# First values and moves out of PSUM of a delta-rule recurrence, put on ScalarE instead of VectorE

### What is the reference?

```python
log_alpha = -jnp.exp(A_log)[None, None, :, None] * jax.nn.softplus(g_raw + dt_bias.reshape(H, DK))
...
M = jnp.tril(M, k=-1)
kexp = kg * jnp.exp(Gg)[:, :, :, None, :]
rhs = (vg - jnp.einsum('bhtid,bhdv->bhtiv', kexp, S)).reshape(b, h, C * Rr, dv)
u = jax.scipy.linalg.solve_triangular(M, rhs, lower=True, unit_diagonal=True)
...
o_intra = jnp.einsum('bhtsm,bhsmv->bhtv', attn, u)
o = SCALE * (o_inter + o_intra)
S_new = jnp.exp(glast)[..., None] * S + jnp.einsum('bhtid,bhtiv->bhdv', kdec, u)
```

### What was edited?

- Inverse: `first` moved two bands of rows of bank 4 to Ys, one on each engine; one ScalarE instruction now moves all 128 rows (bank 4 is set to zero once at the start, so that the rows between hold numbers). The negated move to Zc and the copy to Y4 go from VectorE to ScalarE.
- Recurrence: the first Rs of each sequence (V times a length) and the first S (a negated move out of PSUM) go to ScalarE; the others stay.
- Softplus: the part max(x + bias, 0) becomes a Relu on ScalarE.
- The semaphores are renamed and recounted for it.
- The lists of calls of all four engines, and the tables of banks and `acc` tiles, are laid out anew, and the seam between two passes lies elsewhere: the recurrence's steps 3 to 5 stand at the head of the next pass. ScalarE's list has a fourth table preload, at its head.

The core of the diff:

```diff
@@ -1017,6 +1019,14 @@
                     w.wait_ge(a_decay, nth(s, 3, 1))
                     act(r, r, ACT.Ln, bias=one_c).then_inc(a_decay, 1)
 
+            def above(s):
+                if not 0 <= s < NS:
+                    return
+                h = s % H
+                w.wait_ge(a_decay, nth(s, 3, 0))
+                w.wait_ge(v_C, every(s - 1, 1))
+                act(sp_t[:, :], bank[bank_use["decay", 0, s][0]][:, :], ACT.Relu, bias=dtb[:, h:h + 1]).then_inc(a_relu, 1)
+
             def square(s):
                 if not 0 <= s < NS:
...
                 if not 0 <= s < NS:
                     return
                 w.wait_ge(p_inv[0], nth(s, 2, hb))
-                act(Ys[96:128, :, :].rearrange("p n c -> p (n c)"), bank[4][96:128, 0:256], ACT.Copy).then_inc(a_Ys, 1)
+                act(Ys[:, :, :].rearrange("p n c -> p (n c)"), bank[4][:, 0:256], ACT.Copy).then_inc(a_Ys, 1)
 
             def second(s, hb):
                 if not 0 <= s < NS:
                     return
                 w.wait_ge(p_inv[1], nth(s, 2, hb))
+                w.wait_ge(v_Ztc, every(s, 1))
                 n = slice(8 * hb, 8 * hb + 8)
                 pv = bank[4][:, 256:512].rearrange("p (n c) -> p n c", n=8)
+                act(Zc[32:64, n, 0:32], pv[32:64], ACT.Copy, scale=-1.0).then_inc(a_W, 1)
                 act(Ztf[0:32, n, 32:64], pv[0:32], ACT.Copy, scale=-1.0).then_inc(a_W, 1)
                 act(Ztf[64:96, n, 96:128], pv[64:96], ACT.Copy, scale=-1.0).then_inc(a_W, 1)
+
+            def third(s, hb):
+                if not 0 <= s < NS:
+                    return
+                w.wait_ge(p_inv[2], nth(s, 2, hb))
+                act(Y4[64:128, :, :].rearrange("p n c -> p (n c)"), bank[4][64:128, :], ACT.Copy).then_inc(a_Y4, 1)
 
             def fourth(s, hb):
                 if not 0 <= s < NS:
@@ -1136,6 +1154,21 @@
                 w.wait_ge(p_inv[3], nth(s, 2, hb))
                 act(Ztf[0:64, 8 * hb:8 * hb + 8, 64:128], bank[4][0:64, :].rearrange("p (n c) -> p n c", n=8),
                     ACT.Copy, scale=-1.0).then_inc(a_Z, 1)
+
+            def rhs(s, hb, c):
+                if not 0 <= s < NS:
+                    return
+                u = 8 * hb + c
+                w.wait_ge(a_vt, every(s, 4))
+                w.wait_ge(v_knT, every(s, 1))
+                w.wait_ge(p_sol, nth(s - 1, 16, 14 + hb))
+                act(Rs[:, hb, :], V[:, s % 2, u, :], ACT.Copy, scale=knT[:, s % 2, u:u + 1]).then_inc(a_Rs, 1)
+
+            def update(s, hb, c):
+                if not 0 <= s < NS:
+                    return
+                w.wait_ge(p_upd, nth(s, 14, 2 * c + hb))
+                act(S[:, hb, 1, :], bank[5 + hb][:, 2 * P:3 * P], ACT.Copy, scale=-1.0).then_inc(a_S, 1)
 
             def solve(s, hb, c):
                 if not 0 <= s < NS:
...
@@ -1165,86 +1198,94 @@
             act(posA[:, :], alog, ACT.Exp).then_inc(s_posa, 1)
             act(hbg[:, :], bg2, ACT.Copy, scale=0.5).then_inc(s_posa, 1)
             w.wait_ge(s_posa, 2)
-            w.wait_ge(s_zero, 7)
+            w.wait_ge(s_zero, 8)
             for p in range(-1, NS + 3):
+                solve(p - 3, 1, 2)
+                e.preload_act_table_set("natural_log_exp_and_others")
+                factors(p - 1, 3)
+                solve(p - 3, 0, 3)
+                turned(p - 2, 2)
+                silu_k(p, 0)
+                silu_k(p, 1)
+                tap_k(p, 2)
+                solve(p - 3, 1, 3)
                 turned(p - 2, 3)
-                tap_k(p, 3)
+                solve(p - 3, 0, 4)
+                e.preload_act_table_set("natural_log_exp_and_others")
+                length(p - 2, 1)
+                factors(p - 1, 4)
+                solve(p - 3, 1, 4)
+                tap_v(p - 1, 0)
+                factors(p - 1, 5)
+                solve(p - 3, 0, 5)
                 solve(p - 3, 1, 5)
+                solve(p - 3, 0, 6)
+                decay(p, 0)
+                solve(p - 3, 1, 6)
+                above(p)
+                decay(p, 1)
                 silu_k(p, 2)
                 tap_v(p - 1, 1)
-                solve(p - 3, 0, 6)
-                solve(p - 3, 1, 6)
-                silu_k(p, 3)
-                decay(p, 0)
                 solve(p - 3, 0, 7)
+                silu_v(p - 1, 0)
                 solve(p - 3, 1, 7)
-                silu_v(p - 1, 0)
+                tap_k(p, 3)
                 out_square(p - 3)
                 e.preload_act_table_set("natural_log_exp_and_others")
-                length(p - 2, 1)
+                decay(p, 2)
                 out_root(p - 3, 0)
                 out_root(p - 3, 1)
                 keep(p - 1, 0)
                 tap_k(p, 4)
-                decay(p, 1)
-                decay(p, 2)
+                keep(p - 1, 1)
+                silu_k(p, 3)
+                silu_v(p - 1, 1)
                 gate_out(p - 1)
-                silu_k(p, 4)
-                keep(p - 1, 1)
-                silu_v(p - 1, 1)
+                turned_v(p - 2, 0)
                 shift(p - 2)
                 place(p - 2, 0)
                 place(p - 2, 1)
                 place(p - 2, 2)
                 place(p - 2, 3)
                 tap_v(p - 1, 2)
+                silu_k(p, 4)
+                tap_v(p - 1, 3)
                 first(p - 2, 0)
-                turned_v(p - 2, 0)
+                square(p)
+                second(p - 2, 0)
                 turned_v(p - 2, 1)
+                third(p - 2, 0)
+                turned_v(p - 2, 2)
                 turned(p - 1, 0)
-                second(p - 2, 0)
-                turned_v(p - 2, 2)
+                fourth(p - 2, 0)
                 keep(p - 1, 2)
-                square(p)
-                tap_v(p - 1, 3)
-                fourth(p - 2, 0)
+                turned_v(p - 2, 3)
                 silu_v(p - 1, 2)
-                turned_v(p - 2, 3)
                 first(p - 2, 1)
+                rhs(p - 2, 0, 0)
+                silu_v(p - 1, 3)
                 e.preload_act_table_set("natural_log_exp_and_others")
                 root(p, 0)
+                turned(p - 1, 1)
                 second(p - 2, 1)
                 root(p, 1)
-                turned(p - 1, 1)
                 solve(p - 2, 0, 0)
+                rhs(p - 2, 1, 0)
+                tap_k(p + 1, 0)
+                third(p - 2, 1)
                 factors(p, 0)
+                length(p - 1, 0)
+                update(p - 2, 0, 0)
+                keep(p - 1, 3)
+                fourth(p - 2, 1)
+                solve(p - 2, 1, 0)
+                solve(p - 2, 0, 1)
+                update(p - 2, 1, 0)
                 factors(p, 1)
-                turned(p - 1, 2)
-                fourth(p - 2, 1)
-                length(p - 1, 0)
+                tap_k(p + 1, 1)
+                solve(p - 2, 1, 1)
                 factors(p, 2)
-                solve(p - 2, 1, 0)
-                tap_k(p + 1, 0)
-                factors(p, 3)
-                solve(p - 2, 0, 1)
-                tap_k(p + 1, 1)
-                keep(p - 1, 3)
-                solve(p - 2, 1, 1)
                 solve(p - 2, 0, 2)
-                factors(p, 4)
-                silu_v(p - 1, 3)
-                solve(p - 2, 1, 2)
-                solve(p - 2, 0, 3)
-                tap_k(p + 1, 2)
-                silu_k(p + 1, 0)
-                solve(p - 2, 1, 3)
-                silu_k(p + 1, 1)
-                solve(p - 2, 0, 4)
-                e.preload_act_table_set("natural_log_exp_and_others")
-                factors(p, 5)
-                solve(p - 2, 1, 4)
-                tap_v(p, 0)
-                solve(p - 2, 0, 5)
 
...
 
-            def above(s):
-                if not 0 <= s < NS:
-                    return
-                h = s % H
-                w.wait_ge(a_decay, nth(s, 3, 0))
-                w.wait_ge(a_F, every(s - 1, 12))
-                e.tensor_scalar(sp_t[:, :], bank[bank_use["decay", 0, s][0]][:, :], dtb[:, h:h + 1], 0.0,
-                                ADD, MAX).then_inc(v_relu, 1)
-
             def softplus(s):
                 if not 0 <= s < NS:
                     return
-                w.wait_ge(v_relu, every(s, 1))
...
                 e.transpose(Ztc[:, :, :], Zc[:, :, 0:32]).then_inc(v_Ztc, 1)
 
-            def first(s, hb):
-                if not 0 <= s < NS:
-                    return
-                w.wait_ge(p_inv[0], nth(s, 2, hb))
-                e.tensor_copy(Ys[32:64, :, :].rearrange("p n c -> p (n c)"), bank[4][32:64, 0:256]).then_inc(v_Ys, 1)
-
-            def second(s, hb):
-                if not 0 <= s < NS:
-                    return
-                w.wait_ge(p_inv[1], nth(s, 2, hb))
-                w.wait_ge(v_Ztc, every(s, 1))
-                w.wait_ge(a_Zc, every(s, 1))
-                n = slice(8 * hb, 8 * hb + 8)
-                pv = bank[4][:, 256:512].rearrange("p (n c) -> p n c", n=8)
```

(147 more changed lines are left out.)

212 lines of the change are left out of this document (94 added, 118 removed).

### What did one profiled run look like?

The page is one execution under the profiler, slowest core; times in us unless marked ns, Lnnn a source line. Parts: engine busy times, 40 slices in busy tenths (PEclk is TensorE's granted clock), DMA queues, the critical chain, the costliest instruction groups (busy, mean ns, idle before and its releaser), DMA issues.

```text
span 5489.3 us, 152230 instructions
## 1 busy us (share of the span) xinstructions
PE 4737.0 (86%) x63328; PEld 3318.5 (60%) x63328; DVE 4383.9 (80%) x7951; ACT 3252.4 (59%) x6190; POOL 3128.0 (57%) x5316
## 2 busy tenths in 40 slices
PE   7867888888888888888888888888888888888878
PEld 4435666666666666666666666666666666666655
DVE  1248888888988888888888888888988888898521
ACT  1246666666666666666666666666666666666411
POOL 0007666666666666666666666666666666666500
PEclk9888999999999999999999999999999999999779
DMA  2010000000000000000000000000000000000010
GB/s 79 29 65 21 23 23 23 23 13 22 25 31 27 27 13 22 23 23 23 28 21 22 27 23 23 16 20 23 27 27 23 22 14 22 23 23 8 3 42 16
DMA packets 49329, 135.58 MB, mean 25 GB/s; under 512 B 7040, under 2 KB 28160, under 8 KB 47872
## 3 DMA queue, kind: packets, MB, share of 16 engines
q1 hardware_dynamic: 48640, 125.84, 6.6%
HBM read 111.66 MB, written 14.16 MB: 23 GB/s over the span
## 4 chain that ended last, share of the span: by engine, by line
PE 50%; DVE 28%; ACT 12%; issue 9%; DMA 1%; POOL 1%; SPq 0%; DVEq 0%; ACTq 0%; POOLq 0%
PE bank L639 41%; DVE X L1253 5%; PE bank L289 4%; DVE acc L1256 4%; ACT Ztf L951 3%; DVE LA L1404 3%; ACT L952 2%; PE bank L296 2%; DVE sp_t L1253 2%; DVE Pd L1370 2%; DVE Rs L1256 2%; DVE rn L1253 1%; ACT acc L951 1%; DVE KQ L1253 1%; ACT Us L951 1%
## 5 line engine op out<-in xcount | busy, mean ns | idle before, releaser
L1256 DVE SCALAR_TENSOR_TENSOR acc<-bank,vc,acc 128x510 f32<-128x510 f32 (+2 forms) x1728 | 1277.2, 742 | 129.1 <-ACT acc L951 110.8
L1721 POOL TENSOR_TENSOR LT<-LA,LZ 128x120 f32<-128x120 f32 (+26 forms) x1984 | 936.3, 472 | 150.9
L1724 POOL TENSOR_TENSOR LZ<-LZ,LT 128x120 f32<-128x120 f32 (+26 forms) x1984 | 879.6, 443 | 155.5
L1253 DVE TENSOR_TENSOR X<-KQ,Fl 128x640 f32<-128x640 f32 x1024 | 963.6, 951 | 0.0
L1694 POOL COPY X<-KQ 128x640 f32<-128x640 f32 x256 | 201.6, 788 | 979.2 <-PE bank L639 503.8
L639 PEld LDWEIGHTS bank<-X 128*32 128x32 f32 x32768 | 544.2, 118 | 313.7 <-DVE Pd L1370 156.6
L639 PE MATMUL bank<-X 128*32 128x60 f32 (+1 forms) x32768 | 635.3, 213 | 100.6 <-DVE Pd L1370 55.5
L1673 POOL TENSOR_TENSOR kdec<-KQ,Fe 128x512 f32<-128x512 f32 x256 | 377.6, 1475 | 592.5 <-PE bank L710 592.5
L639 PE MATMUL bank<-xnTm,WK 128*128 128x512 f32 x1280 | 671.6, 651 | 21.7 <-DMA WK<-in_wkq 13.7
L951 ACT ACTIVATE Us<-bank 128x128 f32<-128x128 f32 x1024 | 279.5, 274 | 648.2 <-PE bank L639 647.4
L639 PE MATMUL bank<-Rs,Ztf 128*128 128x128 f32 x2048 | 470.7, 319 | 111.1 <-DVE Rs L1256 88.3
(11 more groups left out here) (137 smaller groups left out, 9711.8 us busy)
## 6 DMA issues: line engine op xcount, KB each, us to landing
WK<-in_wkq SPq DMA_DIRECT2D x64, 704.0 KB, 5.4
WV<-in_wv SPq DMA_DIRECT2D x64, 576.0 KB, 3.9
WO<-in_wo SPq DMA_DIRECT2D x64, 128.0 KB, 2.0
xt<-in_x SPq DMA_DIRECT2D x4, 512.0 KB, 5.9
wut<-in_wu SPq DMA_DIRECT2D x1, 2048.0 KB, 11.4
wuh_d<-wuh SPq DMA_DIRECT2D x1, 2048.0 KB, 6.3
x_d<-x SPq DMA_DIRECT2D x4, 512.0 KB, 3.1
xnT_d<-xT SPq DMA_DIRECT2D x4, 512.0 KB, 2.7
```

Source lines behind the costliest of these rows:

```text
L1253: return e.tensor_tensor(o, a, b, op)
L1256: return e.scalar_tensor_tensor(out=o, in0=a, scalar=sc, in1=b, op0=op0, op1=op1)
L1721: e.tensor_tensor(tmp, LA[:, j + 1:32, 8 * (j % R) + j // R].unsqueeze(2).broadcast_to([P, rr, cc]), LZ[:, j, 0:cc].unsqueeze(1).broadcast ...
L1724: e.tensor_tensor(LZ[:, j + 1:32, 0:cc], LZ[:, j + 1:32, 0:cc], tmp, SUB).then_inc(g_row, 1)
```

### What were the times without the change?

| | before |
|---|---|
| time, median of 3 | 5479.91 us (5477.9 to 5482.68) |
| profiled execution, its own time / its span | 5491.12 us / 5489.3 us |
| PE busy in the span | 4737.0 us (86%) |
| DVE | 4383.9 us (80%) |
| ACT | 3252.4 us (59%) |
| POOL | 3128.0 us (57%) |
| mean granted TensorE clock | 0.933 of full speed |

### What happened to the run time?

The kernel now needs 5.4% less time.

The changed kernel takes 5186.4 us (median of 4, 5182.31 to 5192.97) against 5481.3 us for the kernel before; the ratio is 0.9463, with a 95% interval of 0.9447 to 0.9479. It is 5.4% or 295 us faster. The prediction was 5370 us with a range of 5255 to 5500.

A forecast was written before the change was run, and what follows sets the result against it. VectorE and TensorE together were taken to bound the stage. Gains of 1.2 us for Y4 and 0.5 us for other moves made 1.7 us x 64 stages, 109 us, so 5371 us; predicted 5370 us, range 5255 to 5500.

The forecast's parts named there:

- Step 1: Long middle phase: VectorE (66.1 us busy) and TensorE (65.5) together bound each 74.5 us stage; ScalarE has 26 us to spare.
- Step 2: VectorE's moves to Y4, Zc, Ys, first Rs, first S and the relu leave it: 5.3 us a stage.
- Step 3: ScalarE gains some 6 us a stage, including one or two more table loads at 1.28 us, taken by its idle time.
- Step 4: Of the 5.3 us VectorE gives up, only 1.7 us a stage are won, 109 us over 64 stages.
- 1.2 us for TensorE's wait for Y4: Inverse: part won of TensorE's 2.3 us a stage of weight-load waits, as ScalarE can begin the copy at once.
- 0.5 us for the other moves that TensorE gets late: Inverse and recurrence: gain a stage from Zc, first Rs and first S, which TensorE takes from VectorE late.
- TensorE's 65.5 us: TensorE's own busy time in each middle-phase stage, which the forecast said would stay.
- The way to the other side: ScalarE in recurrence and inverse: two more 1.28 us table loads on the path, about 55 us slower, 5535 us; slower 0.16.

### Why was the prediction wrong?

**What made the kernel faster.** Moves and new order together; neither did it by itself in the kernels that were run. With the moves put on ScalarE and all lists left in the old order the kernel took 5467.7 us (0.3% faster than before). With the new lists and the moves back on VectorE, at the places that the trace of the changed kernel gives, it took 5615.0 us (2.3% slower). Both together take 5186.4 us (5.4% faster). Between two stages of the trace lie 74.97 us before and 69.97 after. Of these 5.0 us, 3.2 are idle time of TensorE (9.0 to 5.8 us a stage), and 1.8 are its busy time for the same work, at a mean granted clock of 0.986 of full speed instead of 0.953. Over the whole span it is 194 us of 309 and 115 of 309.

Which waits went can be read from the idle time in front of TensorE's matmuls. `acc` are VectorE's convolution steps, Rs the later ones of the recurrence, which stay on VectorE, and Pd its masked copies. The first fence is the kernel before, 1000 to 4500 us, the second the changed one, 1000 to 4300 us (us in total, times, longest):

```profile
PE bank L639 <- DVE acc L1256: 71.0, 46, 1.8
...
PE bank L639 <- DVE Rs L1256: 63.4, 146, 1.0
PE bank L639 <- DVE Y L1479: 59.3, 78, 1.0
```

```profile
PE bank L639 <- DVE Pd L1402: 60.5, 45, 1.4
...
PE bank L639 <- ACT Us L953: 42.3, 94, 0.5
...
PE bank L639 <- DVE Rs L1297: 31.3, 95, 0.4
...
PE bank L639 <- DVE acc L1297: 20.5, 47, 0.4
```

The same waits for a stage, in us, also for the kernels that have one half of the change (1000 to 4500 us there):

| TensorE's matmuls wait for | before | moves, old order | new order, moves on VectorE | both |
|---|---|---|---|---|
| the copy to Y4 | 1.27 | 0.72 | 0.19 | none |
| acc | 1.52 | 1.75 | 0.45 | 0.43 |
| the later Rs | 1.36 | 0.40 | 1.21 | 0.66 |
| Us (ScalarE) | 0.37 | 1.35 | 0.66 | 0.90 |
| Pd | 0.76 | 0.78 | 2.09 | 1.28 |

The order took away most of the wait for acc, the moves most of the one for Rs, and either shortened the one for Y4. What each won alone came back elsewhere: without the order as waits for Us, without the moves as waits for Pd and as busy time at a clock of 0.916.

**Step 1, VectorE and TensorE bound the stage together: true in one direction.** With useless work that keeps VectorE busy 6.5 us a stage longer, the changed kernel's stage grew by 7.7 us, to 5688.6 us in all. But with the moves alone VectorE was busy 3.2 us a stage less and the stage was only 0.35 us shorter.

**Step 2, VectorE gives up 5.3 us a stage: right for the moves, smaller in effect.** The moves had that length, but VectorE's busy time fell by 3.9 us, from 66.6 to 62.6. Some other VectorE instructions took longer than before, such as the products with the decay factors, 947 ns then and 992 after, and the differences of C, 760 ns and 907 ns; one took less, a product of KQ with 1230 ns then and 646 after (the last section shows what goes with such a difference).

**Step 3, ScalarE gains some 6 us with one or two more table loads: wrong.** There are 7.0 a stage before and after. A preload was added, but the new order puts the gate's tanh between silus. Before, it had a load of its own ahead of it and another behind; now it follows a silu without one, as ScalarE's timeline of the kernel after shows:

```profile
1718.77 0.61 ACT L954 ACTIVATE V<-acc 128x512 f32<-128x512 f32 x1
1719.41 0.69 ACT L954 ACTIVATE sg<-bank,hbg 128x512 f32<-128x512 f32 x1
```

The Trainium skill, "ScalarE: Activation LUTs", section "Table sets: the hidden batching unit", advises to batch calls by table set and not by function; this trace agrees, as the order saved the load that the preload cost. Busy time of ScalarE rose by 3.4 us a stage, from 48.8 to 52.2, where I had put 6.

**Step 4, the sum of 1.7 us a stage: this is the step that failed.** It added 1.2 us for TensorE's wait for Y4 and 0.5 us for the other moves that TensorE gets late, and measured were 5.0; the 0.5 us came from no measured wait. It took these waits as all that could be won, with TensorE's 65.5 us held fixed. Three things were wrong in it.
- The new order had almost no term of its own. I read it as a setting for the moves, and it is what makes them worth something: the same moves in the old order won 0.35 us a stage. There VectorE's 3.2 us turned into waits of its own, and TensorE's waits for the most part changed their cause: its weight loads waited for Us 133.2 us over 3500 us instead of 77.2. The new order also took away a wait that no move touches, the 1.1 us a stage for acc, and the sum did not have it at all.
- The 1.2 us for Y4 were no price of the move. In the old order the move cut the weight loads' wait for Y4 from 2.3 to 1.7 us a stage, half of what I had counted, and other waits took its place. With moves and order together none of it is left. In the new order it was down to 0.8 us a stage (36.2 us over 3500 us) even with the copy on VectorE.
- TensorE's busy time is not fixed. It was read at a clock of 0.95, and at 0.986 it was 1.8 us a stage less. The sum had no term for it.

**The way to the other side did not come.** It was that two more table loads and ScalarE's place in the recurrence would make the kernel slower, 5535 us. Its price took off the 1.7 us of gain, though it was to be undiminished by any gain; without that 2.56 us in 64 stages are 164 us. The table loads are not there. With its longer list ScalarE hands Us on somewhat later: TensorE's weight loads wait for it 92.8 us over 3300 us, 2.0 us a stage, against 77.2 us over 3500, 1.7 us a stage, and its matmuls 0.9 against 0.4. That is less than what the other waits gave.

**The clock.** In the kernel before the granted clock is below full speed in parts of most stages. One such fall, in three windows of 4 us (TensorE's busy us come first, the granted clock stands ahead of the DMA share):

```profile
2516.00:2520.00 4.00, 3.07 (x51) 1.77 (x50) 3.94 (x7) 1.16 (x3) 2.08 (x2) 1.00 0.66 205
2520.00:2524.00 4.00, 3.28 (x88) 2.79 (x90) 3.93 (x6) 1.12 (x2) 0.00 (x0) 0.71 0.35 131
2524.00:2528.00 4.00, 4.00 (x86) 3.38 (x89) 2.06 (x6) 2.89 (x4) 0.16 (x1) 0.50 0.00 0
```

TensorE was busy 3.07 and 3.28 us of 4, where a stage at full clock (2308.00 to 2380.59 us) has 62.97 of 72.59, or 3.47 of 4. Then its clock stood at 0.50, that is 1.2 instead of 2.4 GHz, while it was busy all the time. Of 53 stages before, 19 ran at full clock throughout, with a median of 72.6 us; of 54 after, 29, with a median of 69.0. The Trainium skill, "TensorE: Matmul & The Clock Gate", Part 1, says that the throttled state is the default and that activity releases it. These windows agree in direction; for the other falls it was not looked up. But the idle time of a stage does not settle its clock: the new lists with the moves on VectorE had 8.0 us idle at a clock of 0.916, and the kernel before 9.0 at 0.953. What decides it was not tested.

**What stays open.** Which of the new lists matters most was not separated, nor the new tables of banks and `acc` tiles from the lists. In the old order one wait of VectorE for ScalarE (1.85 us a stage) was mended alone: the kernel took 5470.6 us, no less, and VectorE waited 1.6 us a stage more for TensorE instead (206.6 against 131.5 us over 3500 us). So at that place TensorE's old list came next as the bound. That this holds at the other places is argued, not shown. Also, my places for the calls in the kernels with one half of the change were not searched for: places chosen by eye for the moves on VectorE made 6265.3 us, and places read from the trace 5615.0. Whether better places would bring the new order alone nearer to 5186 us stays open.

### What carries over to other kernels?

Where every engine works off a fixed list, time taken off the busiest engine is worth what its list can put in its place. The same moves won 0.3% in the old lists and 5.4% with lists laid out for them, so an offload should be priced with its order, and a measurement of the move alone says little of it. Before moving one call ahead of a wait, look up in the trace when its operands come: in the kernel with the moves and the old lists, one product put earlier in VectorE's list cost 2.6%, 5611.1 instead of 5470.6 us.

### What was not expected of the hardware?

- Useless VectorE instructions of the same form on SBUF took 646 ns in the mean with 55 columns and 258 ns with 72, by where they stood in the list (timeline of the changed kernel with useless work put on VectorE, start and length in us, two instructions in each line):

```profile
1732.46 2.50 POOL L1689 TENSOR_TENSOR kexp<-KQ,Fe 128x512 f32<-128x512 f32 x2
...
1732.82 2.21 DVE L1299 SCALAR_TENSOR_TENSOR scr<-cs 128x55 f32<-128x55 f32 x2
...
1735.62 0.45 DVE L1299 SCALAR_TENSOR_TENSOR scr<-cs 128x55 f32<-128x55 f32 x2
```

The difference goes with GpSimd. The slow pair ended at 1735.03 us, just behind GpSimd's two products (1734.96 us), and the fast pair had none beside it. Of the 360 with 55 columns between 1000 and 4500 us, 192 had GpSimd active for less than a tenth of their time and took 216 ns in the median; the other 168 had it active for over nine tenths and took 1194 ns. VectorE's product of KQ with rn took 0.68 us in 23 of 47 stages of the kernel before and about 1.76 us in the other 24, where GpSimd worked beside it; in the changed kernel it stands where GpSimd does nothing and takes 0.65 us each time. So how long such an instruction takes goes with its place in the list against GpSimd's. No run changed GpSimd's work alone, so the cause is not tested.

- A change of table set cost its 1.28 us and no more. In the changed kernel, ScalarE's timeline has the load at 1691.95 us, right behind a copy, and the next function starts 1.30 us after it:

```profile
1691.65 0.29 ACT L953 ACTIVATE Us<-bank 128x128 f32<-128x128 f32 x1
1691.95 1.28 ACT L1214 ACT_TABLE_LOAD   x1
1693.25 0.32 ACT L954 ACTIVATE kn<-kn,cs 128x32 f32<-128x32 f32 x1
```

The Trainium skill, "ScalarE: Activation LUTs", section "What ACT_TABLE_LOAD costs", gives 1283 ns for the load, which the trace has to the nanosecond, and about 2.66 us in all with a drain; here the measurement decides, and no drain shows.

- The preload at the head of ScalarE's new list found the set of exp and logarithm in place (since the preload before it only functions of that set and copies had run) and took 1283 ns all the same, 47 times in 47 stages. In ScalarE's timeline it stands at 1685.10 us, and the load before it at 1667.56.
